# 52 counted halves in place of 48 in a graph network's relational layers

### What is the reference?

```python
def _rgcn_layer(x, W, SW, b, src, dst, rel):
    xt = jnp.einsum('nd,rde->rne', x, W)          # W: 8 x 128 x 128
    msg = xt[rel, src]                            # one row per edge
    agg = jax.ops.segment_sum(msg, dst, num_segments=x.shape[0])
    return jax.nn.relu(agg + x @ SW + b)
...
x = _layernorm(x + _L0_gnn_ref(x, ..., edge_index))                # layers 0, 1
x = _layernorm(x + _L1_gnn_ref(x, ..., edge_index, edge_type_8))   # layers 2, 3
```

### Which lines change?

`MADE`, the number of counted halves, goes from 48 to 52; layer 2 still uses 40. The first node that layer 3 gathers moves from 1,536 to 1,664. `RGROUPS`, the groups of relational keys, goes from 6 to 7, and these are turned by four and three rather than by threes. The bases of the keys lie in another tile, as seven groups need more room.

```diff
-USED, MADE = 40, 48
+USED, MADE = 40, 52
...
 RGROUPS = -(-MADE * HALF // (PAIR * P))
 RSTRIPS = RGROUPS * P
+
+REL_SETS = [range(g, min(g + 4, RGROUPS)) for g in range(0, RGROUPS, 4)]
...
-        rel_bases = xT[:, STRIPS + RSTRIPS:STRIPS + 2 * RSTRIPS].rearrange("p (g e) -> p g e", e=P)
+        rel_bases = tin[:, 0:RSTRIPS].rearrange("p (g e) -> p g e", e=P)
...
-        key_events = [("strips", g) for g in range(GROUPS)] + [("relations", n) for n in range(RGROUPS // 3)]
+        key_events = [("strips", g) for g in range(GROUPS)] + [("relations", n) for n in range(len(REL_SETS))]
...
-                    nc.scalar.activation(rel_cols[:, 1, n * 3 * P:(n + 1) * 3 * P], ps[:, KEY_BANK, 0:3 * P], ACT.Copy).then_inc(cols_copied, 1)
+                    at = slice(REL_SETS[n][0] * P, (REL_SETS[n][-1] + 1) * P)
+                    nc.scalar.activation(rel_cols[:, 1, at], ps[:, KEY_BANK, 0:at.stop - at.start], ACT.Copy).then_inc(cols_copied, 1)
...
-                    for a in range(3):
-                        last = nc.tensor.transpose(ps[:, KEY_BANK, a * P:(a + 1) * P], rel_rows[:, 3 * n + a, :], ident[:, :])
+                    for a, g in enumerate(REL_SETS[n]):
+                        last = nc.tensor.transpose(ps[:, KEY_BANK, a * P:(a + 1) * P], rel_rows[:, g, :], ident[:, :])
```

### What does the profiler show before the change?

The page is one execution under the profiler, slowest core; times in us unless marked ns, Lnnn a source line. Parts: engine busy times, 40 slices in busy tenths (PEclk is TensorE's granted clock), DMA queues, the critical chain, the costliest instruction groups (busy, mean ns, idle before and its releaser), DMA issues.

```text
span 1621.8 us, 25393 instructions
## 1 busy us (share of the span) xinstructions
PE 1486.1 (92%) x9744; PEld 925.5 (57%) x9744; DVE 785.5 (48%) x2390; ACT 524.8 (32%) x749; POOL 913.4 (56%) x931
## 2 busy tenths in 40 slices
PE   1479989999879999999999999999999999999996
PEld 1364554444436656656665666664566666656665
DVE  8989992224756766657666675741010011001101
ACT  1465540001444545546455554640000000000000
POOL 6700000000067777767777777647777777777775
PEclk9999999999989999999999999999999999999997
DMA  5311241352455555555455555424566665555651
GB/s 136 122 82 82 123 173 52 143 204 102 183 198 174 186 184 174 211 200 201 163 199 203 200 209 179 134 88 143 211 217 217 216 223 216 210 210 183 219 184 48
DMA packets 67473, 275.85 MB, mean 170 GB/s; under 512 B 19988, under 2 KB 25854, under 8 KB 54676
## 3 DMA queue, kind: packets, MB, share of 16 engines
q1 hardware_dynamic: 37940, 213.87, 34.2%
q0 software_dynamic: 29408, 60.29, 13.3%
HBM read 153.70 MB, written 120.38 MB: 169 GB/s over the span
## 4 chain that ended last, share of the span: by engine, by line
PE 73%; DVE 14%; DMA 4%; POOL 4%; issue 3%; ACT 1%; POOLq 0%; DVEq 0%; ACTq 0%
PE ps L1385 39%; PE ps L1408 9%; DVE hot_mem L1667 9%; PE ps L1263 8%; PE ps L1297 7%; PE ps L1449 3%; PE ps L1306 2%; DMA node_id<-table_rel,edges 2%; PE ps L1435 2%; POOL node_id L798 2%; DMA acc<-table_rel,edges 2%; POOL acc L798 1%; DVE xn L1917 1%; POOL acc L741 1%; PE ps L1265 0%
## 5 line engine op out<-in xcount | busy, mean ns | idle before, releaser
L798 POOL DMA_INDIRECT node_id<-table_rel,edges x445 | 434.8, 977 | 502.3 <-DMA table_rel<-node_id 358.3
L798 POOL DMA_INDIRECT acc<-table_rel,edges x429 | 419.2, 977 | 157.8 <-issue 107.9
L1385 PE MATMUL ps<-blocks,raw 128*128 128x512 f16 x1500 | 441.0, 381 | 7.8 <-DVE xn L1917 7.8
L929 ACT ACTIVATE blocks<-ps 128x800 f16<-128x800 f32 x384 | 319.0, 836 | 226.8 <-PE ps L1297 225.2
L1385 PE MATMUL ps<-blocks,dinv 128*128 128x512 f16 x1200 | 381.4, 381 | 0.0
L1809 DVE TENSOR_SCALAR hot_mem<-cell_h,rel_cols 128x128 f16<-128x128 f16 x768 | 166.4, 269 | 156.4 <-PE ps L1297 154.4
L1408 PEld LDWEIGHTS ps<-raw,node_id 128*128 128x128 f32 x996 | 188.2, 194 | 85.7 <-issue 24.1
L1385 PE MATMUL ps<-blocks,edges 128*128 128x512 f16 x600 | 228.6, 381 | 0.0
L1812 DVE TENSOR_SCALAR hot_mem<-cell_h,rel_cols 128x400 f16<-128x400 f16 x768 | 227.9, 338 | 0.0
L1408 PEld LDWEIGHTS ps<-raw,acc 128*128 128x128 f32 x962 | 178.1, 191 | 67.6 <-issue 11.3
L1385 PEld LDWEIGHTS ps<-blocks,raw 128*128 128x128 bf16 x1500 | 160.1, 113 | 95.4 <-issue 15.4
(11 more groups left out here) (183 smaller groups left out, 1279.4 us busy)
## 6 DMA issues: line engine op xcount, KB each, us to landing
rcounts<-blocks SPq DMA_DIRECT2D x44, 1600.0 KB, 5.9
blocks<-rcounts SPq DMA_DIRECT2D x44, 1600.0 KB, 7.1
counts<-blocks SPq DMA_DIRECT2D x6, 3200.0 KB, 10.5
blocks<-counts SPq DMA_DIRECT2D x5, 3200.0 KB, 10.3
table_rel<-node_id SPq DMA_DIRECT2D x50, 256.0 KB, 2.1
table_rel<-xn SPq DMA_DIRECT2D x50, 256.0 KB, 2.5
node_id<-table_rel,edges POOLq DMA_INDIRECT x445
acc<-table_rel,edges POOLq DMA_INDIRECT x429
```

Of the source, the lines that this page charges most:

```text
L798: nc.gpsimd.indirect_dma_start(got[m % GATHERS][:, j, :], None, tables_rel[layer - 2], bass.IndirectOffsetOnAxis(ap=row_i[:, first + j:fir ...
L929: nc.scalar.activation(to.rearrange("p t (b m) -> p t b m", b=2), ps[:, strip_bank(k):strip_bank(k) + 2, 0:RCELLS].rearrange("p b (m t) -> ...
L1385: last = nc.tensor.matmul(ps[:, bank, 0:2 * HCOLS], part, half_pairs[u % 2][:, :, t * HCOLS:(t + 1) * HCOLS], start=(k == 0), stop=(k == T ...
```

### How long did it take before?

| | before |
|---|---|
| time, median of 3 | 1624.52 us (1624.02 to 1626.9) |
| the profiled execution's own time | 1623.69 us |
| its span | 1621.8 us |
| TensorE busy | 1486.1 us (92%) |
| GpSimd busy | 913.4 us (56%) |
| VectorE busy | 785.5 us (48%) |
| ScalarE busy | 524.8 us (32%) |
| indirect DMAs | 445 + 429 = 874 |
| granted clock, mean | 0.986 |

### What was predicted before the run?

The prediction took TensorE to bound both relational layers, with GpSimd almost as full. TensorE's added work of 38.8 us, less 10 us of stalls, plus 1 us of preparation, gave about +29 us: 1653 us, range 1641 to 1664.

### What happened to the run time?

Run time went up by 1.2%.

| | before | after |
|---|---|---|
| time, median | 1624.68 us (1624.02 to 1626.9, 6 runs) | 1644.04 us (1643.35 to 1645.9, 6 runs) |
| ratio | | 1.0118 (95%: 1.0105 to 1.0131) |
| span of the profiled execution | 1621.8 us | 1643.6 us |

The change costs 19.4 us, 1.2%, and the interval lies clear of 1. Where, the two traces say by three instants: the first sum matmul of layer 2, the first of layer 3, and the last of layer 3 (its start; the 0.38 us of that matmul count to the end stretch). The differences are those of single profiled executions, so they add up to the spans' 21.8 us.

The account below looks back on a forecast made before the run.

Parts of the forecast that it names:

- What bounds the layers: Both relational layers: TensorE is the bound, sums starting each 0.217 us; GpSimd almost as full, about 1.23 us a gather.
- The work added in layer 3: Layer 3, TensorE: 150 sum matmuls, +32.5 us, and one quad, about 1.5 us; some 36 messages fewer, -6.1 us.
- The stalls given back: Layer 3: relieving GpSimd of 32 gathers gives back only TensorE's stalls on late gathers, estimated at 10 us.
- Layer 2: Layer 2, TensorE: 32 strips for four more halves at 0.34 us, +10.9 us.
- The preparation: Ahead of the layers: turning seven groups of keys rather than six adds perhaps 1 us.
- The sum: Whole kernel: 38.8 - 10 + 1, about +29 us, predicted as 1653 us.
- The way to the other side: Layer 3: GpSimd's queue paces it, 39 us come off, layer 2 pays 11, about 1596 us; chance of faster 0.04.

Follow-up runs that it names:

- Layer 3's part of the change put in alone: Kernel before, but layer 3 sums 52 halves (four others' counts loaded a second time) and gathers 128 nodes fewer; 1636.1 us, ratio 1.0057.
- layer 2's part alone: Kernel after, but layer 3 sums only the 48 halves of before, the four new ones made and stored, then unused; 1634.47 us, ratio 1.0047.

### Why was the prediction right, and which terms were off?

The main cause of the 19.4 us: the change has TensorE make and sum four more halves (groups of 32 nodes that are summed from counts and not from gathered rows). That gives it about 40 us more work, 11 us in layer 2 and 29 us in layer 3, and only some 18 us of time that TensorE had lost in layer 3 came back for it. GpSimd is relieved of 32 gathers of 1.25 us, 40 us, but TensorE was so close behind it in layer 3 that this relief is worth only TensorE's stalls on late gathers. Layer 3's part of the change put in alone cost 10.4 us and layer 2's part alone 8.8 us.

In layer 3 the time goes by the longer of two queues. Before, GpSimd's 405 gathers took 506 us, and TensorE's own work 489 us (504.9 us less 13.0 us idle and 3.3 us lost at the lower clock). After, the same prices give 466 us for 373 gathers and 517 us for TensorE, and the layer's sums took 516.5 us. Of the other kernels the longer queue says 489 us with the 32 gathers left out (493.6 measured) and 521 us with 150 sum matmuls done twice (526.2 measured).

- **What bounds the layers.** The prediction read from the distance between the starts of matmuls (0.217 us for a sum, though each is shown as 0.38 us long) that TensorE was full in both layers and GpSimd almost as full. In layer 3 before the change it was the other way round by a little: GpSimd issued without a real pause, and TensorE lost 16 of 505 us. What the prediction made of it held, because the two were only 17 us apart and the change puts TensorE ahead: 150 sum matmuls done twice in the kernel before, with nothing else changed, cost 19.0 us; 32 gathers left out, with nothing else changed, gained only 14.0 us.
- **The work added in layer 3.** It was priced at 32.5 us for 150 sums and 1.5 us for a quad (the step that multiplies four halves with the weights), less 6.1 us for 36 messages (a message adds one gathered chunk to its nodes). The messages were 32 (64 instructions fewer: 1,958 before, 1,894 after), so -5.4 us; the work is 28.6 us.
- **The stalls given back: the term that was mis-sized.** The prediction counted 23 sums fewer in one stretch of 100 us of layer 3 (1,100 to 1,200 us) than in the next, 5 us, and scaled this by eye to 10 us for the layer. That stretch alone lost about 9 us, 5.6 us idle and 3.3 us at the lower clock. Layer 3 from its first sum to the span's end grew by 10.4 us (11.6 in the sums, -1.2 at the end), for 28.6 us of work, so about 18 us came back: 11.6 us of TensorE's idle time, which fell from 13.0 to 1.4 us, 3.3 us of lower clock after two late gathers, and 1.2 us at the end. Where the last 2 us came from is not shown; the trace counts a matmul as busy to a modelled end, so a short wait can hide behind it. This term makes about 8 of the nearly 10 us by which the forecast of +29 us was too high.
- **Layer 2.** 32 strips (two matmuls each, to make the counts of the four new halves) at 0.34 us, +10.9 us, were booked in full, and nothing for the rest of that work. Layer 2 became 9.0 us longer, and its part alone cost 8.8 us. That the booking came so near is in part luck. With the new halves' strip matmuls left out, 1.9 us of the cost remained, which was booked at nothing; the matmuls made 6.4 us of the layer's length. The same number of strip matmuls put into the old kernel lengthened the layer by only 4.9 us. A price per matmul holds there only as far as the plan has no gaps: layer 2 had 23.5 us of idle time, and the added matmuls closed one wait of 2.3 us and the stretch at the lower clock behind it. In the kernel after, that wait is gone as well, but two new ones, 2.5 us together, stand a little later; what brings them about, no run separates.
- **The preparation.** About 1 us was booked for the seventh group of keys. The first sum of layer 2 came 2.4 us later, but in a kernel whose preparation was that of before it came 1.7 us later too, so nothing can be told of this term.
- **The sum.** 38.8 - 10 + 1 is 29.8 us, where the prediction wrote about 29 and forecast a time 28.5 us above the one before. The time of 1644.04 us lies 3 us above the lower end of the range from 1641 to 1664 us, since the two largest errors point the same way: stalls too small, strips too dear.
- **The way to the other side.** That GpSimd's queue paces layer 3, and that the time falls to 1596 us, was half right: a gather each 1.25 us without a pause, 405 of them in 506 us, was the longer queue before. But TensorE's was nearly as long, and with 32 gathers left out TensorE's own work stopped the gain at 14.0 us, a good third of 39.

The Trainium skill, in "Perfetto Trace Analysis", section "Identifying the Most-Contended Engine", says that matmul busy share is a poor measure of how near TensorE is to its limit, since matmuls are pipelined. The trace agrees, if only by a little: layer 3's sums before were 97% busy (491.87 of 504.9 us), which leaves 13.0 us, and still 28.6 us of added work lengthened them by only 11.6 us, so that 17.0 us found room.

The Trainium skill, in "TensorE: Matmul & The Clock Gate", section "Back-to-back issue gap", has about 216 ns for 512 columns as the gap of an isolated matmul and 131 ns as the sustained one in a stream with weight loads; an estimate by the latter would put the 150 sums at 19.7 us. Here the stream with a weight load for each sum ran at 0.217 us, and the measurement decides.

### What carries over to other kernels?

Where two engines run side by side and both are near their limit, moving work from one to the other pays at most the stalls between them, and costs the full price of the work on the other: before moving it, add up each engine's own work and see which is the longer after the move. Here a pair of halves costs TensorE 16.3 us of sums (75 at 0.217 us) less 2.7 us for 16 messages, and spares GpSimd 20 us (16 gathers at 1.25 us), which looks like a gain; but TensorE was only 17 us short of GpSimd in the layer, and two pairs were moved. Measure the relief alone by leaving the work out. Read TensorE's pace from the distance between starts, and look for its slack in the number of matmuls that start in equal stretches, since idle time shows only a part of it: here a late gather also cost TensorE half its speed for some 3 us, and that counts as busy.

### What did the runs show that was not expected?

GpSimd's indirect DMAs here have a steady beat of 1.25 us, 0.94 us shown busy and 0.30 us of issue between two, also where a wait is already fulfilled. In the end stretch, after the last sum, that beat still sets the time. The last gathers of the kernel after:

```profile
1627.85 0.94 POOL L800 DMA_INDIRECT acc<-table_rel,edges  x1 [0.30 <-issue]
1629.10 0.94 POOL L800 DMA_INDIRECT acc<-table_rel,edges  x1 [0.30 <-issue]
1630.35 0.94 POOL L800 DMA_INDIRECT acc<-table_rel,edges  x1 [0.30 <-issue]
```

They come 6 to 9 us after the last sum started (1621.2 us), because the program releases gathers by sums two slots back. So the end stretch stayed at 22 to 24 us although GpSimd had waited for sums earlier in the layer: the time it was spared did not shorten the end.
